# Attention over 16 heads with a softmax across the heads: TensorE adds eight partial heads in one unit of four, and GpSimd multiplies two heads of an older unit

**Profiler page.** How to read it: one execution, slowest core, us unless ns; L and a number is a source line. 1 busy time by engine, 2 the same in 40 slices (tenths; PEclk the granted TensorE clock), 3 DMA queues, 4 the chain that set the end, 5 groups by cost and what they waited for, 6 DMA issues and landing times.

```text
span 1237.7 us, 38896 instructions
## 1 busy us (share of the span) xinstructions
PE 1211.8 (98%) x15776; PEld 786.0 (64%) x15776; DVE 1180.5 (95%) x648; ACT 864.8 (70%) x1975; POOL 1144.8 (92%) x809
## 2 busy tenths in 40 slices
PE   6999999999999999999999999999999999999997
PEld 4367666666666666666666666666666666666665
DVE  8446999999999999999999999999999999999998
ACT  5535777777777677777777677777777777777773
POOL 5427999999999999999999999999999999999997
PEclk9999999999999999999999999999999999999999
DMA  2510001000110100000011100110011100000000
GB/s 79 124 45 28 29 28 36 36 27 28 36 68 35 38 36 32 25 33 36 34 51 44 47 30 25 36 36 31 23 52 60 37 29 36 36 29 25 36 28 19
DMA packets 32995, 47.73 MB, mean 39 GB/s; under 512 B 14384, under 2 KB 18608, under 8 KB 32944
## 3 DMA queue, kind: packets, MB, share of 16 engines
q1 hardware_dynamic: 32512, 46.60, 11.0%
q10 hardware_dynamic: 432, 0.40, 0.1%
HBM read 26.03 MB, written 4.19 MB: 24 GB/s over the span
## 4 chain that ended last, share of the span: by engine, by line
PE 93%; DVE 5%; ACT 2%; issue 1%; ACTq 0%; DVEq 0%
PE context_bank L1069 25%; PE scores L1011 22%; PE normalizers L1081 22%; PE scores L1041 17%; DVE mx L821 2%; PE scores L981 2%; PE context_bank L955 1%; PE scores L971 1%; DVE ex L829 1%; DVE ex L837 1%; PE scores L911 1%; ACT ex L644 0%; PE scores L976 0%; ACT ex L647 0%; PE context_bank L927 0%
## 5 line engine op out<-in xcount | busy, mean ns | idle before, releaser
L507 POOL TENSOR_TENSOR xnT<-ex 128x1024 f32<-128x1024 f32 x256 | 618.7, 2417 | 49.6 <-ACT ex L650 49.5
L821 DVE TENSOR_REDUCE mx<-scores 128x128 bf16<-128x2048 f32 x256 | 584.6, 2284 | 16.0 <-PE scores L1011 15.8
L829 DVE TENSOR_TENSOR ex<-ex,normalizers 128x2048 f32<-128x2048 f32 x250 | 569.2, 2277 | 2.7 <-ACT normalizers L613 2.5
L1069 PE MATMUL context_bank<-ex,v_st 128*32 128x128 f32 x8192 | 378.0, 281 | 4.4 <-DVE ex L837 3.9
L512 POOL TENSOR_TENSOR w_sb<-xnT 128x512 f32<-128x512 f32 x256 | 327.5, 1279 | 20.1
L1011 PE MATMUL scores<-q_st,k_st 72*128 72x128 bf16 x4096 | 326.3, 221 | 3.6 <-ACT ex L644 2.5
L1011 PEld LDWEIGHTS scores<-q_st,k_st 72*128 72x128 bf16 x4096 | 231.5, 98 | 115.0 <-issue 88.7
L1081 PE MATMUL normalizers<-w_sb,ident 128*128 128x128 f32 x2048 | 295.2, 287 | 1.4 <-POOL w_sb L512 0.7
L1069 PEld LDWEIGHTS context_bank<-ex,v_st 128*32 128x32 f32 x8192 | 178.3, 108 | 165.6 <-issue 108.4
L1081 PEld LDWEIGHTS normalizers<-w_sb,ident 128*128 128x128 f32 x2048 | 247.8, 191 | 56.2 <-issue 34.8
L1041 PE MATMUL scores<-mx,neg_ident 128*128 128x512 bf16 x1024 | 264.0, 380 | 1.6 <-DVE mx L821 1.6
(11 more groups left out here) (119 smaller groups left out, 296.5 us busy)
## 6 DMA issues: line engine op xcount, KB each, us to landing
k_st<-k_parts SPq DMA_DIRECT2D x64, 288.0 KB
v_st<-v_pad SPq DMA_DIRECT2D x64, 256.0 KB, 2.4
q_st<-q_parts SPq DMA_DIRECT2D x48, 96.0 KB
k_parts<-ex SPq DMA_DIRECT2D x12, 128.0 KB, 2.3
q_parts<-ex SPq DMA_DIRECT2D x12, 128.0 KB, 2.4
x_sb<-x SPq DMA_DIRECT2D x4, 256.0 KB, 5.1
out<-hid SPq DMA_DIRECT2D x3, 256.0 KB, 2.6
w_sb<-w SPq DMA_DIRECT2D x1, 640.0 KB, 3.7
```

Of the source, the lines that this page charges most:

```text
L507: pool.tensor_tensor(sum2[:, j % 2, :], e[:, 0:1024], e[:, 1024:2048], ALU.add).then_inc(s_pair, 1)
L821: dve.tensor_reduce(mx[:, par, :], all_heads(par), AX.X, ALU.max).then_inc(s_m, 1)
L829: dve.tensor_tensor(e, e, r, ALU.mult).then_inc(s_p, 1)
L1069: ins = pe.matmul(ps_c[32 * jj:32 * jj + 32, P * s:P * s + P], v_st[:, (k // QS) % 2, h, :], ex[:, k % EBUF, P * h:P * h + P], start=False ...
```

**Timings so far.**

- time, median of 3 (lowest to highest): 1241.6 us (1239.8 to 1241.73)
- profiled execution: 1239.52 us, its span 1237.7 us
- PE busy: 1211.8 us, 98%
- DVE busy: 1180.5 us, 95%
- POOL busy: 1144.8 us, 92%
- ACT busy: 864.8 us, 70%
- granted TensorE clock: full
- L821, DVE maximum, x256: 584.6 us, mean 2284 ns
- L829, DVE product, x250: 569.2 us, mean 2277 ns
- L507, POOL first addition, x256: 618.7 us, mean 2417 ns
- L512, POOL second addition, x256: 327.5 us, mean 1279 ns
- L1081, PE sum z, x2048: 295.2 us, mean 287 ns

**Reference program.**

```python
xn = layernorm(x)                                   # 2048 tokens, 128 features
Q, K, V = (heads(xn @ W.T + b) for W, b in ...)     # 16 heads of 8 dimensions
scores = einsum('bhqd,bhkd->bhqk', Q, K) / sqrt(8)
attn = softmax(scores, axis=1)                      # across the 16 heads, not across the keys
context = einsum('bhqk,bhkd->bhqd', attn, V)
out = x + context @ Wo.T + bo + ffn(xn)             # ffn: routed experts and one shared MLP
```

**Patch.** In the units with j % 4 == 1 GpSimd makes no `sum4`; TensorE adds the eight heads of `sum2` instead of four of `sum4`. In the same step GpSimd multiplies heads 14 and 15 of the unit five steps back (j % 4 == 0) by 1/z. VectorE multiplies 14 heads of such a unit instead of 16. The waits are counted anew, and the context of such a unit also waits for GpSimd's product.

```diff
         def heads_of_vector(u):
-            return (11, 10, 11, 10)[u - LAST_EXACT] if u >= LAST_EXACT else H
+            return (11, 10, 11, 10)[u - LAST_EXACT] if u >= LAST_EXACT else (H - TWO if u % 4 == 0 else H)
+        TWO = 2
+        def eighths(j):
+            return j % 4 == 1
+        def shared_probs(j):
+            return j % 4 == 0
...
-                wait(pool, s_quad, u - 1)
+                if eighths((j - 2) % BODY):
+                    wait(pool, s_z, u - 1)
+                elif exists(u - 2):
+                    wait(pool, s_quad, quads_done(j - 2, qb, pair))
                 pool.tensor_tensor(sum2[:, j % 2, :], e[:, 0:1024], e[:, 1024:2048], ALU.add
                                    ).then_inc(s_pair, 1)
+                if eighths(j):
+                    if exists(u - LAG):
+                        k = j - LAG
+                        pool.wait_ge(s_r, pairs + k // 2 + 1)
+                        p = ex[:, k % EBUF, P * (H - TWO):].rearrange("p (h n) -> p h n", n=P)
+                        pool.tensor_tensor(p, p, in_pair(rr, k).unsqueeze(1).broadcast_to([P, TWO, P]),
+                                           ALU.mult).then_inc(s_pg, 1)
+                    return
...
-                r = r_of(k).unsqueeze(1).broadcast_to([P, H, P])
-                e = ex[:, k % EBUF, :].rearrange("p (h n) -> p h n", n=P)
+                h = H - TWO if shared_probs(k % BODY) else H
+                r = r_of(k).unsqueeze(1).broadcast_to([P, h, P])
+                e = ex[:, k % EBUF, 0:P * h].rearrange("p (h n) -> p h n", n=P)
                 dve.tensor_tensor(e, e, r, ALU.mult).then_inc(s_p, 1)
...
                 pe.wait_ge(s_p, u + 1)
+                if shared_probs(k % BODY) and not (isinstance(u, int) and u >= LAST_EXACT):
+                    pe.wait_ge(s_pg, products_done(k, qb, pair))
...
-            def z_sum(u, k):
-                pe.wait_ge(s_quad, u + 1)
+            def z_sum(u, k, qb, pair):
+                if eighths(k % BODY):
+                    pe.wait_ge(s_pair, u + 1)
+                else:
+                    pe.wait_ge(s_quad, quads_done(k, qb, pair))
                 wait(pe, s_p, min(u - LAG + 1, LAST) if isinstance(u, int) else u - LAG + 1)
-                for h in range(4):
+                parts, n = (sum2, 8) if eighths(k % BODY) else (sum4, 4)
+                for h in range(n):
                     ins = pe.matmul(z_of(k), ident[:, :],
-                                    sum4[:, k % 2, P * h:P * h + P], start=(h == 0), stop=(h == 3))
+                                    parts[:, k % 2, P * h:P * h + P], start=(h == 0), stop=(h == n - 1))
                 ins.then_inc(s_z, 1)
```

More of the change, by code:

```diff
@@ L265, in heads_of_vector, with quads_done, products_done @@
         def heads_of_vector(u):
-            return (11, 10, 11, 10)[u - LAST_EXACT] if u >= LAST_EXACT else H
+            return (11, 10, 11, 10)[u - LAST_EXACT] if u >= LAST_EXACT else (H - TWO if u % 4 == 0 else H)
[4 more added lines that the diff above has]
+            return j % 4 == 0
+        def quads_done(j, qb, pair):
+            return (qb * PAIRS + pair) * 6 + sum(not eighths(i) for i in range(j + 1)) \
+                if j >= 0 else (qb * PAIRS + pair) * 6 - sum(not eighths(i % BODY) for i in range(j + 1, 0))
+        def products_done(j, qb, pair):
+            return (qb * PAIRS + pair) * 2 + sum(shared_probs(i) for i in range(j + 1)) \
+                if j >= 0 else (qb * PAIRS + pair) * 2 - sum(shared_probs(i % BODY) for i in range(j + 1, 0))
         def exact(u):
@@ L850, in last_reciprocals @@
                 dve.wait_ge(s_rc, u - 2)
+                dve.wait_ge(s_pg, (UNITS - 8) // 4 + 1)
                 dve.reciprocal(pair_of(rr, u), pair_of(neg_z, u)).then_inc(s_rl, 1)
@@ L1135, in step @@
                 if exists(u - 1):
-                    z_sum(u - 1, j - 1)
+                    z_sum(u - 1, j - 1, qb, pair)
                 if filling:
@@ L1149, in _ @@
                     pe.wait_ge(s_zc, UNITS - 1)
-                    z_sum(UNITS - 1, BODY - 1)
-                wait(pe, s_pg, u - LAST_EXACT + 1)
+                    z_sum(UNITS - 1, BODY - 1, NB - 1, PAIRS - 1)
+                if u >= LAST_EXACT:
+                    pe.wait_ge(s_pg, (UNITS - 8) // 4 + 1 + u - LAST_EXACT + 1)
                 context(u, u - UNITS + BODY, False, NB - 1, PAIRS - 1)
```

**Estimate beforehand.** VectorE, TensorE and a serial loop through both were each taken to bound a unit at 4.4 us. Added matmuls, 0.89 us less some 0.1 of slack, times 64, gave 51 us more: 1292 us, range 1266 to 1308 us.

**Effect.** Slower: a run takes 4.1% more time than it did.

The changed kernel takes 1292.1 us (median of 4 runs, 1290.93 to 1292.85) against 1240.78 us for four runs of the kernel before: ratio 1.0414, 95% interval 1.0401 to 1.0426, or 51.3 us more. Divided by the 64 long sums that is 0.80 us for each.

A forecast was written before the change was run, and what follows sets the result against it.

The forecast's parts named there:

- TensorE without a gap: TensorE's groups in the steady stage: said to follow without a gap from the next unit's last scores to the next shift.
- The price of 0.89 us: Long sum z, one in four: eight more recorded matmuls, 1.09 us less a 0.20 us gap, cost about 0.89 us.
- The relief of VectorE: VectorE's product, two of sixteen heads fewer: 0.27 us less per four units, next maximum at most about 0.09 us earlier.
- The serial loop of shift, exponentials, scores and maximum: Loop through TensorE and VectorE, 4.4 us per unit: cannot run ahead, since the shared banks hold one unit at a time.
- three things as long as a unit: Steady stage: VectorE's product and maximum, TensorE's groups and the loop through both were each said to last 4.4 us.
- the 0.1 us of slack: Long step, ahead of the shift: some 0.1 us of hidden slack taken off 0.89 us, shift about 0.8 us later.
- The strongest counter-case: TensorE's groups hide VectorE waits of 0.9 us per four units; VectorE sets the pace, 17 us gained; chance of faster 0.12.

**Why the prediction was right, and where its sum was off.**

**The main cause.** The kernel became 51.3 us slower because TensorE issues eight more recorded matmuls in 64 sums z, in a stretch in which it has no free time. The trace after has 1.99 us from start to start for such a sum and 1.08 us for the others, and the step from shift to shift is 5.27 us there and 4.37 us elsewhere. With four of the eight heads summed and the rest of the change kept, the kernel took 1236.63 us; with the long sums alone, VectorE multiplying all heads and GpSimd none, it took 1292.27 us. So the matmuls are sufficient for the loss, and nothing else in the change adds to it.

**TensorE without a gap: right.** The prediction read from start times that TensorE works all the way from the last scores of the next unit to the next shift. Eight recorded matmuls put right behind z, where they delay no z, also cost 48 us in 62 places (1288.78 us). TensorE's time itself is what was missing. What the prediction read from one step holds nearly everywhere: from 600 to 900 us before the change, the weight loads of 28 sums z were released by GpSimd's second addition, but after 0.21 us on average, where their gap is 0.20 us anyway.

The Trainium skill, Perfetto Trace Analysis, section Identifying the Most-Contended Engine, calls matmul busy time a poor measure of how close TensorE is to its roofline and names MFU and the busy share of LDWEIGHTS instead. Before the change that share was 64% and matmuls were at 98%. For this question the 98% pointed the right way, as 0.80 us of the additional 0.91 us was paid. The share of the loads was no measure of the time that was free.

**The price of 0.89 us: right within 0.02 us.** The prediction took 1.09 us for a sum of four heads and subtracted a gap of 0.20 us that comes once per group; the trace after shows 0.91 us. The Trainium skill, FP8 and Floating Point Precision, section TensorE Precision Notes, has float32 as four passes, and TensorE: Matmul & The Clock Gate, section Wait — 56ns, not 53.3ns?, has 55.6 ns between the starts of matmuls of 128 columns at full clock. Four heads would then be an estimated 16 x 55.6 = 890 ns, and the trace agrees with its 0.91 us. The granted clock was 1.00, the level of 2.4 GHz, from 600 to 900 us before and after the change.

**The relief of VectorE is worth almost nothing: right.** The prediction gave the shorter product at most 0.09 us per four units, as the next maximum would then wait for its scores. Without the long sums the rest of the change, GpSimd's relief included, gained 3.9 us, which is 0.06 us per four units; the maximum started 2.14 us after a short product and 2.20 us after a full one, so that 0.06 us of the 0.27 us came through. Together with the long sums the relief gained nothing: 1292.1 us with it and 1292.27 us without.

**The serial loop of shift, exponentials, scores and maximum: right, and shown by itself.** With GpSimd, TensorE and VectorE all relieved in every unit the kernel still took 1223.62 us, 14 us less and not 69 us, and TensorE and VectorE waited for each other once per unit. With TensorE alone relieved (two heads in each z) it gained 2.8 us, and the chain that ended last then ran 44% through GpSimd and 21% through VectorE. Before the change several limits stood within 0.1 us of each other, so each relief that was tried brought almost nothing, while an added load on TensorE was paid nearly in full.

**GpSimd was a fourth limit, which the prediction did not count.** It named three things as long as a unit. Before the change GpSimd's first additions follow each other every 4.41 to 4.42 us, with its other two operations between them and no idle time:

```profile
701.38 2.39 POOL L507 TENSOR_TENSOR xnT<-ex 128x1024 f32<-128x1024 f32 x1
703.86 1.28 POOL L512 TENSOR_TENSOR w_sb<-xnT 128x512 f32<-128x512 f32 x1
705.10 0.72 POOL L485 TENSOR_TENSOR newton<-neg_z,r 128x256 f32<-128x256 f32 x1
705.79 2.41 POOL L507 TENSOR_TENSOR xnT<-ex 128x1024 f32<-128x1024 f32 x1
...
710.21 2.40 POOL L507 TENSOR_TENSOR xnT<-ex 128x1024 f32<-128x1024 f32 x1
```

This did not touch the forecast, since the added work was TensorE's.

**The step that missed: where the 0.1 us of slack lies.** The prediction subtracted some 0.1 us as slack ahead of the shift in the long step, so that it would come 0.8 us late, and worked that size out of no row. By the start times of the shifts, the mean long step took 5.27 us, and the same steps took 4.41 us before the change: 0.86 us of the 0.91 us arrived, so the slack there was 0.05 us. The other three steps took 4.40, 4.40 and 4.37 us on average, against 4.43, 4.40 and 4.41 us before (the first eight steps of the run and those over 5.5 us left out): another 0.07 us came back there. With the eight matmuls behind z, and nothing taken off VectorE or GpSimd, the four steps had the same mean lengths. So the relief of these engines is not what came back; that they, idle in the long step, afterwards hold TensorE less is the likely reading, but no run isolates it. Four steps grew by about 0.80 us together, and so the sum of 1292 us was met by some luck, with about half of that term in the wrong place.

**The strongest counter-case fell.** It was that TensorE's groups hide waits of 0.9 us per four units, so that VectorE sets the pace and 17 us are gained. The mean long step took 5.27 us and the same steps 4.41 us before, so of the 0.91 us added at most 0.05 us filled a hidden wait there.

**A wait that looks like the cause.** After the change VectorE waits 49.6 us for ScalarE's copy of 1/z, almost exactly the loss, because that copy stands behind the copy of the late z. With as many additional matmuls put behind z instead, that wait was 2.5 us, the maximum waited 58.5 us for scores, and the loss per sum was 0.78 us against 0.80 us. The idle time of VectorE stood at a different wait in each kernel, with the same cause.

**What to carry to other kernels.**

When an engine issues in a fixed order and its groups start without a gap, price additional instructions by their start-to-start time, less the gap that each group pays once, and count them in full, here 0.91 us of which 0.80 us was left after four steps. Before giving work from one engine to another, look for the loop that ties them together: where several engines and the loop have nearly the same length, relieving one brings at most the distance to the next, here 0.06 us of 0.27 us. When a new wait is as large as the loss, move it by an experiment that keeps the suspected cause and leaves that wait out.

**What was not expected.**

With TensorE, VectorE and GpSimd all relieved the loop did not have one length: from shift to shift it took 4.35 us in most of the steady stage, and 4.41 us in the first seven steps of the three later blocks of queries and in the last seven of the run. The additional 0.06 us lies between the shift and its first exponential, which starts 643.64 - 643.16 = 0.48 us after the shift in a long step and 604.43 - 604.01 = 0.42 us after it in a short one. The last scores end as much later, 2.02 us against 1.96 us after the shift. Why ScalarE starts later there is open.
